# Down products of sixteen experts: split fp32 on 84 and 64 rows, or plain fp32 on column groups

### What is the reference?

```python
scores = sigmoid(x @ gate_weight.T)
capacity = ceil(n / E * TOP_K)                       # 148
topk_score, topk_ids = top_k(scores.T, capacity)
xg = x[topk_ids]
gate = silu(einsum('ecd,efd->ecf', xg, Wg))          # 768 hidden features
up = einsum('ecd,efd->ecf', xg, Wu)
out = einsum('ecf,edf->ecd', gate * up, Wd)          # the down product
out = out * topk_score[..., None]
y = zeros((n, d)).at[topk_ids.reshape(-1)].add(out.reshape(-1, d))
y = y + silu(h @ Ws_g.T) * (h @ Ws_u.T) @ Ws_d.T
```

### What was edited?

The down product is computed in plain fp32 straight from `hT` and the loaded weights. The 148 rows are cut in 128 and 20 in place of 84 and 64. The first 128 rows are four groups of 32, each on its own 32 columns of the array, with all 192 features moving (`down_rows`). For the other 20 rows the features are cut in four pieces of 48, each on its own group of columns, into another bank (`down_rest`). ACT copies these four pieces into one tile (`rest`), and DVE scales the two parts in two instructions. The splitting on ACT and DVE is removed. The refill of the down weights waits for the down product in place of the splitting. Gathers, scatters, transposes and index lists follow the cut of 128 and 20.

```diff
-PART = [(0, 84), (84, 64)]
-HC = PART[0][1]
-HPAD = 2 * HC - CAP
+PART = [(0, P), (P, CAP - P)]
+RC = CAP - P
+
+
+
+MG = 32
+QG, QD = 32, D // 4
...
+        rest = sb("rest", [RC, 2, D])
...
-        hhi = sb("hhi", [P, 2, FT * CAP + HPAD], F32R)
-        hlo = sb("hlo", [P, 2, FT * CAP + HPAD], F32R)
-        dhi = sb("dhi", [P, 2, FT * D], F32R)
-        dlo = sb("dlo", [P, 2, FT * D], F32R)
...
-        LAST_OUT = [bank[5], bank[0]]
+        rest_ps = bank[7][:, 0:QD]
...
-                    sp.wait_ge(s["dlo_done"], i * 2 + k + 1)
+                    sp.wait_ge(s["o_done"], i * 2 + k + 1)
...
-                    pool.wait_ge(s["ob_done"], e + 1 + (hf if e == E - 1 else 0))
+                    pool.wait_ge(s["ob_done"], 2 * e + 1 + hf)
...
-            def high(e, k, hf, free=None):
-
-                act.wait_ge(s["h_done"], e * 2 + hf + 1)
-                if free is not None:
-                    act.wait_ge(s["o_done"], free)
-                a_(hhi[:, k, 3 * hf * CAP:3 * (hf + 1) * CAP],
-                   hT[:, k, 3 * hf:3 * hf + 3, :].rearrange("p f c -> p (f c)"), ACT.Copy).then_inc(s["hhi_done"], 1)
-
-            def high_down(k, ready):
-
-                act.wait_ge(ld_wd[k], ready)
-                a_(dhi[:, k, :], ring[:, k, WD:WLEN], ACT.Copy).then_inc(s["dhi_done"], 1)
-
             act.wait_ge(s["shh_done"], UNITS)
-            high_down(0, 16)
             evac_lists(1)
             act.wait_ge(s["shd_ps"], NT)
             gathered(0, 0)
             silu(0, 0)
-            high(0, 0, 0)
             gathered(1, 1)
             silu(0, 1)
-            high(0, 0, 1)
-
-            def step(e, k, ready, free=None, last=False, group=None):
+
+            def copy_rest(e, k):
+
+
+                act.wait_ge(s["o_done"], e + 1)
+                for i in range(4):
+                    ins = a_(rest[:, k, i * QD:(i + 1) * QD], rest_ps[i * QG:i * QG + RC, :], ACT.Copy)
+                ins.then_inc(s["rest_done"], 1)
+
+            def step(e, k, last=False, group=None):
                 silu(e, 0)
-                high(e, k, 0, free)
-                high_down(k, ready)
                 if group is not None:
                     evac_lists(group)
+                copy_rest(e - 1, 1 - k)
                 if not last:
                     gathered(e + 1, 1 - k)
                 silu(e, 1)
-                high(e, k, 1)
...
             def outputs(e, k):
                 dve.wait_ge(s["o_done"], e + 1)
-                v.tensor_tensor(ob[:, k, :, :], bank[5][0:HC, 0:2 * D].rearrange("p (h d) -> p h d", h=2),
-                                scs[:, bass.ds(e, 1), :].rearrange("p o h -> p (o h)").unsqueeze(2)
-                                .to_broadcast([HC, 2, D]), ALU.mult).then_inc(s["ob_done"], 1)
-
-            def low(e, k, hf):
-
-                dve.wait_ge(s["hhi_done"], e * 2 + hf + 1)
-                c = slice(3 * hf * CAP, 3 * (hf + 1) * CAP)
-                v.tensor_tensor(hlo[:, k, c], hT[:, k, 3 * hf:3 * hf + 3, :].rearrange("p f c -> p (f c)"),
-                                hhi[:, k, c].bitcast(F32), ALU.subtract).then_inc(s["hlo_done"], 1)
-
-            def low_down(e, k):
-
-                dve.wait_ge(s["dhi_done"], e + 1)
-                v.tensor_tensor(dlo[:, k, :], ring[:, k, WD:WLEN], dhi[:, k, :].bitcast(F32),
-                                ALU.subtract).then_inc(s["dlo_done"], 1)
+                v.tensor_tensor(ob[:, k, 0, :], bank[5][:, 0:D],
+                                scs[:, bass.ds(e, 1), 0].to_broadcast([P, D]), ALU.mult).then_inc(s["ob_done"], 1)
+                dve.wait_ge(s["rest_done"], e + 1)
+                v.tensor_tensor(ob[0:RC, k, 1, :], rest[:, k, :],
+                                scs[0:RC, bass.ds(e, 1), 1].to_broadcast([RC, D]), ALU.mult).then_inc(s["ob_done"], 1)
 
             def step(e, k, pair=None, scat=None, group=None):
                 hidden(e, k, 0)
                 if pair is not None:
                     choice(pair)
-                low(e, k, 0)
-                low_down(e, k)
                 if scat is not None:
                     dve.wait_ge(s["scat"], scat)
                 outputs(e - 1, 1 - k)
                 if group is not None:
                     read_idx(group)
                 hidden(e, k, 1)
-                low(e, k, 1)
...
-            for hf, (_, n) in enumerate(PART):
-                dve.wait_ge(s["o_done"], E + hf)
-                v.tensor_scalar(ob[0:n, 1, hf, :], LAST_OUT[hf][0:n, 0:D], scs[0:n, E - 1, hf:hf + 1], None,
-                                ALU.mult).then_inc(s["ob_done"], 1)
+            outputs(E - 1, 1)
...
-            def down(k, e1):
-
-                pe.wait_ge(s["dlo_done"], e1)
-                pe.wait_ge(s["hlo_done"], e1 * 2)
-                for hf in range(2):
-                    o = bank[5][0:HC, hf * D:(hf + 1) * D]
-                    for f in range(FT):
-                        w, c = slice(f * D, (f + 1) * D), slice(f * CAP + hf * HC, f * CAP + (hf + 1) * HC)
-                        t_.matmul(o, hhi[:, k, c], dhi[:, k, w], start=(f == 0), stop=False)
-                        t_.matmul(o, hhi[:, k, c], dlo[:, k, w], start=False, stop=False)
-                        mm = t_.matmul(o, hlo[:, k, c], dhi[:, k, w], start=False, stop=(f == FT - 1))
-                mm.then_inc(s["o_done"], 1)
+            def down_rows(k, a, b):
+
+                for f in range(a, b):
+                    for g in range(P // MG):
+                        c = slice(g * MG, (g + 1) * MG)
+                        mm = t_.matmul(bank[5][c, 0:D], hT[:, k, f, c], ring[:, k, WD + f * D:WD + (f + 1) * D],
+                                       start=(f == 0), stop=(f == FT - 1), skip_group_check=True)
+                return mm
+
+            def down_rest(k, a, b):
+
+                for f in range(a, b):
+                    for g in range(4):
+                        o = WD + f * D + g * QD
+                        mm = t_.matmul(rest_ps[g * QG:g * QG + RC, :], hT[:, k, f, P:CAP],
+                                       ring[:, k, o:o + QD], start=(f == 0), stop=(f == FT - 1),
+                                       skip_group_check=True)
+                return mm
+
+            def down(k, e1, ready):
+
+                pe.wait_ge(ld_wd[k], ready)
+                pe.wait_ge(s["h_done"], e1 * 2)
+                down_rows(k, 0, FT)
+                down_rest(k, 0, FT).then_inc(s["o_done"], 1)
...
-            pe.wait_ge(s["dlo_done"], E)
+                step(i * 2 + 1, 1, i * 16 + 16, i * 16 + 16, i * 32 + 64)
+                step(i * 2 + 2, 0, i * 16 + 32, i * 16 + 16, i * 32 + 64)
+            step(E - 1, 1, 16 * (E // 2), 16 * (E // 2), 0, last=True)
+            pe.wait_ge(s["ob_done"], 2 * E - 2)
+
+            pe.wait_ge(ld_wd[1], 16 * (E // 2))
             for part in range(2):
-                pe.wait_ge(s["hlo_done"], 2 * E - 1 + part)
-                for hf, (c0, n) in enumerate(PART):
-                    o = LAST_OUT[hf][0:n, 0:D]
-                    for f in range(part * 3, part * 3 + 3):
-                        w, c = slice(f * D, (f + 1) * D), slice(f * CAP + c0, f * CAP + c0 + n)
-                        t_.matmul(o, hhi[:, 1, c], dhi[:, 1, w], start=(f == 0), stop=False)
-                        t_.matmul(o, hhi[:, 1, c], dlo[:, 1, w], start=False, stop=False)
-                        mm = t_.matmul(o, hlo[:, 1, c], dhi[:, 1, w], start=False, stop=(f == FT - 1))
-                    if part:
-                        mm.then_inc(s["o_done"], 1)
+                pe.wait_ge(s["h_done"], 2 * E - 1 + part)
+                down_rest(1, 3 * part, 3 * part + 3)
+                mm = down_rows(1, 3 * part, 3 * part + 3)
+            mm.then_inc(s["o_done"], 1)
```

More of the change, by code:

```diff
@@ L236, in vit_kernel @@
         lists = sb("lists", [P, CAP])
[L237 to L241, removed]
+        idxf = sb("idxf", [P, GX, 2, NCOL])
+        idn = sb("idn", [P, E, 2], U32)
+        idm = sb("idm", [P, E, 2], U32)
+        sc1 = sb("sc1", [P, E, 2])
+        scs = sb("scs", [P, E, 2])
+        rest = sb("rest", [RC, 2, D])
         coflat = co[:, :, :].rearrange("p s d -> p (s d)")
-        xg = coflat[0:HC, 0:4 * D].rearrange("p (k h d) -> p k h d", k=2, h=2)
-        ob = coflat[0:HC, 4 * D:8 * D].rearrange("p (k h d) -> p k h d", k=2, h=2)
+        xg = coflat[:, 0:4 * D].rearrange("p (k h d) -> p k h d", k=2, h=2)
+        ob = coflat[:, 4 * D:8 * D].rearrange("p (k h d) -> p k h d", k=2, h=2)
         ug = conv[:, 0:2 * 396].rearrange("p (k c) -> p k c", k=2)
-        with ExitStack() as first:
-            RB = first.enter_context(nc.sbuf_tensor("RB", [P, 2 * NSLOT * D], F32))
+        RB = sb("RB", [P, 2 * NSLOT * D])
         VA = RB[:, 0:NSLOT * D].rearrange("p (s d) -> p s d", s=NSLOT)
@@ L284, in vit_kernel @@
             sel_done c_ps pos_done oh_done list_ps list_sb idx_ps idx_done shg_ps shs_done shu_done shh_done shd_ps base_done base_st
```

(56 more changed lines are left out.)

### What did one profiled run look like?

One profiled execution on the slowest core, in us unless ns is written; L12 is line 12 of the kernel. 1 busy time (PEld: TensorE's weight loads), 2 busy tenths in 40 slices (PEclk: granted clock), 3 DMA queues, 4 the chain that ended last, 5 costly groups with the idle time before them and its releaser, 6 DMA issues.

```text
span 316.8 us, 5473 instructions
## 1 busy us (share of the span) xinstructions
PE 263.0 (83%) x2125; PEld 214.2 (68%) x2125; DVE 185.8 (59%) x411; ACT 110.1 (35%) x198; POOL 140.9 (44%) x145
## 2 busy tenths in 40 slices
PE   0769925569678998867899999999999999999970
PEld 0768925224345443756698899988988988989960
DVE  1499999985951788366475665444445344445430
ACT  2994003241343443001143334423334433334410
POOL 4023741264770634005435884663355654442342
PEclk9999975557957999789999999999999999999996
DMA  8999656000120000001364657756577666567111
GB/s 229 278 294 323 207 190 259 8 0 0 51 68 4 0 0 0 3 25 42 93 217 154 180 197 252 233 145 177 208 252 253 203 178 182 196 249 238 16 14 14
DMA packets 17142, 44.63 MB, mean 141 GB/s; under 512 B 2810, under 2 KB 10708, under 8 KB 15076
## 3 DMA queue, kind: packets, MB, share of 16 engines
q1 hardware_dynamic: 12468, 40.08, 36.7%
q0 software_dynamic: 4096, 3.64, 7.8%
q10 hardware_dynamic: 560, 0.67, 0.7%
HBM read 40.67 MB, written 3.71 MB: 140 GB/s over the span
## 4 chain that ended last, share of the span: by engine, by line
PE 64%; DVE 24%; DMA 4%; issue 3%; POOL 2%; ACT 1%; SPq 1%; POOLq 1%; DVEq 0%; ACTq 0%
PE fw L1177 10%; PE fw L1184 9%; PE fw L1179 8%; PE bank L1198 6%; PE bank L1200 5%; PE bank L1199 5%; DMA ring<-in_xtok 4%; PE bank L1168 4%; DVE st L680 3%; DVE st L670 3%; PE bank L1128 2%; DVE RA L854 2%; PE fw L1075 2%; PE fw L1073 2%; PE bank L1010 2%
## 5 line engine op out<-in xcount | busy, mean ns | idle before, releaser
L482 POOL DMA_INDIRECT out<-co,idn x32 | 47.0, 1467 | 64.9 <-DMA out<-co,idn 34.9
L473 POOL DMA_INDIRECT co<-x3d,idm x32 | 40.5, 1264 | 30.9 <-DVE scs L873 18.6
L894 DVE TENSOR_TENSOR conv<-conv,fw 128x444 f32<-128x444 f32 x32 | 19.8, 617 | 53.0 <-ACT conv L607 53.0
L1198 PE MATMUL bank<-dhi,hhi 128*84 128x192 f32 x180 | 45.9, 255 | 0.1
L1200 PE MATMUL bank<-dhi,hlo 128*84 128x192 f32 x180 | 45.3, 252 | 0.0
L1199 PE MATMUL bank<-dlo,hhi 128*84 128x192 f32 x180 | 45.2, 251 | 0.0
L1177 PE MATMUL fw<-conv,ring 128*128 128x148 f32 x192 | 43.1, 306 | 0.6 <-ACT conv L602 0.6
L1179 PE MATMUL fw<-conv,ring 128*128 128x148 f32 x192 | 39.8, 289 | 0.0
L378 POOL TENSOR_TENSOR rs<-ve,half 112x4 f32<-112x4 f32 (+3 forms) x15 | 15.6, 1039 | 46.3 <-DVE ve L687 26.8
L607 ACT ACTIVATE conv<-fw 128x444 f32<-128x444 f32 x32 | 17.3, 542 | 51.7 <-PE fw L1186 51.7
L1184 PE MATMUL fw<-conv,ring 64*128 64x148 f32 x192 | 32.6, 303 | 0.0
(11 more groups left out here) (185 smaller groups left out, 501.5 us busy)
## 6 DMA issues: line engine op xcount, KB each, us to landing
ring<-in_Wexp SPq DMA_DIRECT2D x16, 1152.0 KB, 5.6
ring<-in_Wexp SPq DMA_DIRECT2D x16, 576.0 KB, 7.1
RA<-in_xT SPq DMA_DIRECT2D x2, 1344.0 KB, 18.1
ring<-in_xtok SPq DMA_DIRECT2D x2, 672.0 KB, 10.6
ring<-in_xtok SPq DMA_DIRECT2D x1, 1344.0 KB, 19.4
RA<-in_xT SPq DMA_DIRECT2D x1, 1008.0 KB, 20.9
wsh<-in_Wsh SPq DMA_DIRECT2D x1, 864.0 KB, 16.4
x3d<-u SPq DMA_DIRECT2D x5, 168.0 KB, 2.1
```

What stands on the lines that cost most here:

```text
L473: g_.indirect_dma_start(out=xg[0:n, e % 2, hf, :], out_offset=None, in_=x3d, in_offset=row_list(idm[0:n, e, hf:hf + 1])).then_inc(gath[e % ...
L482: g_.indirect_dma_start(out=out_rows, out_offset=row_list(idn[0:n, e, hf:hf + 1]), in_=ob[0:n, e % 2, hf, :], in_offset=None, compute_op=A ...
L894: v.tensor_tensor(hT[:, k, 3 * hf:3 * hf + 3, :].rearrange("p f c -> p (f c)"), sg[:, hf, :], bank[2 * hf + 1][:, 0:3 * CAP], ALU.mult).th ...
L1198: t_.matmul(o, hhi[:, k, c], dhi[:, k, w], start=(f == 0), stop=False)
```

### What were the times without the change?

| | before |
|---|---|
| median of 3 runs | 321.08 us (318.59 to 321.58) |
| the profiled execution, its own time | 318.81 us |
| its span | 316.8 us |
| mean granted TensorE clock | 0.915 |
| PE busy | 263.0 us (83%) |
| PE weight loads busy | 214.2 us (68%) |
| DVE busy | 185.8 us (59%) |
| ACT busy | 110.1 us (35%) |
| POOL busy | 140.9 us (44%) |

### Faster or slower?

The kernel now needs 3.6% less time.

The kernel after takes 308.89 us (median of 4 runs, 306.57 to 310.89) against 320.9 us (318.59 to 321.58): the ratio is 0.9636, with a 95% interval of 0.9551 to 0.972. It is faster by 3.6%. The span of the profiled execution fell from 316.8 to 306.4 us.

The account below looks back on a forecast made before the run. TensorE was taken to bound the experts: down products 1.9 + 1.2 = 3.1 us against 3.25, a gain of 0.15 us, 2.4 us over 16 experts, plus 1 us in the tail, about 4 us: 317 us, range 305 to 340 us.

Parts of the forecast that it names:

- TensorE sets the pace, the splitting lies beside it: Expert stretch: TensorE busy 20.00 of 20 us; removing the splitting on ACT and DVE was counted as nothing.
- The four groups of 32 columns run at once, 1.9 us: Down product, 128 rows: four column groups overlap, one record costs 40 ns, 48 records 1.9 us per expert.
- 25 ns for each of the 48 small records, 1.2 us: Down product, 20 packed rows: 48 records of 48 columns at 25 ns each, 1.2 us per expert.
- the ideal that the prediction named and did not trust: Packed 20 rows: 10 ns for each record of 48 columns; 25 ns was taken instead.
- the 45 ns of small fp32 products on one group: Packed 20 rows: upper value for a small record, with 16 ns seen in bf16 as the lower.
- The tail may give 1 us: After the last expert: one round over ACT and DVE less may give 1 us more.
- The two halves of each fp32 product hold up the other groups, 352 us: Down product: only two groups overlap, records about 80 ns, kernel about 352 us; slower by over 1% had chance 0.33.
- The prediction took the cut as neutral: Transposes: cutting rows 128/20 in place of 84/64 leaves their columns alike; no cost counted.

### Why was the prediction right, and where its sizes were off?

The main cause of the gain is the packing of the last 20 rows: four groups of columns of the array take 48 features each, side by side. Without packing each product moves 192 features, however few rows sit in the array as weights: split products (three in fp32r for one in fp32) started 0.09 us apart with 20, 64 and 84 rows, and plain fp32 took 2.05 us for 20 rows and 2.15 us for 128. So the second piece of rows, 64 of them before, cost as much as the first. Cut to 20 rows and packed, it takes 0.63 us per expert. With the packing alone taken away it took 2.05 us, and the kernel 331.61 us, 4.7% slower than the kernel before (interval 1.7 to 7.6%).

The step of one expert on TensorE comes apart in measured parts:

```
before, 84 + 64 rows, split products            9.41 us
cut in 128 + 20 alone                           9.82 us   +0.41
20 rows packed in plain fp32                    9.02 us   -0.80
128 rows in plain fp32 on four column groups    8.77 us   -0.25
```

The second step changes the number format too, and that alone would have cost time: as split products the 20 rows took 1.59 us (cut in 128 + 20 alone), in plain fp32 without packing 2.05 us.

- "TensorE sets the pace, the splitting lies beside it": right for the experts. With the splitting put back on ACT and DVE and used by nobody, an expert still took 8.77 us. It was not quite free: 311.06 us against 308.89 us. In the tail the scaling of the last expert but one, and with it the chain of scatters, came later (1.4 us), and one wait of TensorE ahead of the transposes of expert 6 grew from 1.03 to 1.98 us. The forecast put both at nothing.
- "The four groups of 32 columns run at once, 1.9 us": right, 1.97 us measured. The forecast did not say that one product over all 128 columns would do nearly as well; it measured 2.15 us, and the expert 8.96 us in place of 8.77, so the groups are worth 0.19 us per expert on these rows. Of the last 0.25 us in the list above the number format thus brings only 0.06 us (8.96 us with one plain product against 9.02 us with three split ones).
- "25 ns for each of the 48 small records, 1.2 us": this term was mis-sized. They start 10 ns apart, the ideal that the prediction named and did not trust, and with the change to the next records they take 0.63 us. The step gained 0.64 us where 0.15 us was forecast (at best 0.7), and that is why the kernel gained 12 us and not 4 (the terms of the forecast add up to 3.4), 308.89 us and not 317 us, still within 305 to 340 us. The term went wrong at its upper bound, the 45 ns of small fp32 products on one group: those rows ran at a granted clock of 0.50, while the down products run at 1.00. At full clock the same bound would be some 22 ns (an estimate, 45 ns halved), for 24 columns of data where the new records have 48. A value between 16 and 22 ns would have made the term some 0.9 us, so the clock explains a part of the miss and not all. The row of the kernel before for that stretch (us, busy us of PE, PEld, DVE, ACT and POOL with their instructions, granted clock, DMA share, GB/s):

```profile
51.50:53.20 1.70, 1.70 (x38) 1.63 (x35) 1.60 (x6) 0.81 (x1) 1.12 (x1) 0.50 0.52 210
```

- "The tail may give 1 us": 0.84 us, from 2.46 to 1.62 us between the last hidden product and the first scaling.
- "The two halves of each fp32 product hold up the other groups, 352 us": did not occur. The records of the 128 rows average 1.97 / 48 = 41 ns, where that rival wanted 80 ns. Its 352 us lay outside the range of 305 to 340 us, so the range left out the strongest loss that the forecast named.
- The prediction took the cut as neutral because it looked at the transposes alone. It is not: with the cut alone in the kernel before, the time rose by 1.8%. For the products it is not neutral because split products with 128 rows as weights start 0.11 us apart and not 0.09. So split products on the 128 rows beside packed 20 rows brought no more than plain fp32: that kernel took about 313 us, where the 89 ns of the narrower ones would have given some 304 us.

### What carries over to other kernels?

Count what TensorE does for a small product by the columns of data that move, not by the rows of weights: a remainder of 20 rows costs as much as 128 (2.05 against 2.15 us here) unless its features are cut and laid side by side on column groups. Cut the rows so that one piece fills the array and the remainder packs fourfold, and judge the cut only together with the packing, for the cut alone can be a loss. When work is taken off engines beside the path, expect nothing in the steady steps, and look at single waits and at the tail, where the last results queue for it. Before a price is taken from a row, read the granted clock of that row's stretch.

### What did the runs show of the hardware that was not expected?

- Small fp32 records (weights 128 x 20, data 128 x 48) on four column groups start 10 ns apart at full clock, though each lasts 206 ns; on one group, fp32 records of 192 columns with the same weights took 2.05 us for 12, or 43 ns for each 48 columns (an estimate in proportion). The Trainium skill, "TensorE: Matmul & The Clock Gate", Part 3 on packing, has products at different tile positions of the array run concurrently; the trace agrees.
- fp32r records with 192 columns of data start 0.09 us apart with 20, 64 or 84 columns of weights and 0.11 us apart with 128. The same page, section "LDWEIGHTS (loading the stationary operand)", puts a weight load at its columns divided by 1.2 in ns. By that rule 128 columns are 107 ns and 84 columns 70 ns (estimates from the page), and the trace agrees: only the former is longer than the 0.09 us at which the narrower ones start. Plain fp32 records of 192 columns start 0.16 us apart with 128 columns of weights, so a load of that length is no limit for them.
- Four groups of 32 columns ran the same 128 rows in 1.97 us where one product per tile over the whole array took 2.15 us. The whole records start 0.16 us apart like four grouped ones (4 x 41 ns); the difference lies at the ends, 0.1 us more by the third record and 0.1 us more between the last and the packed records behind it. Why is not shown.
